# The end of a mixture-of-experts kernel: turning the output inside PSUM and storing it from two queues

## The diff under test

The sum of the first seven experts (`acc`) and the weighted output of the last (`part`) are turned by plain products with the identity. They add up in one PSUM bank, so that VectorE adds `base` once instead of twice. All eight tiles of `acc` are turned after the last chunk's products; before, four of them were turned ahead of those. The tokens are finished in three pieces, four tiles, two and two, in banks 2, 3 and 6. Each piece is stored in two transfers, one issued by SyncE and the other by ScalarE; before, SyncE issued all.

```diff
+LAST_TILES = ((0, 4, 2), (4, 6, 3), (6, 8, 6))
...
-            for half in range(2):
-                h4 = slice(4 * half, 4 * half + 4)
-                sp.wait_ge(s["v_fin"], half + 1)
-                for jp in range(2):
-                    sp.dma_start(outv[jp, :, h4], fin[64 * jp:64 * jp + 64, h4]).then_inc(s["out_done"], 16)
-            sp.wait_ge(s["out_done"], 64)
+            for n, (ta, tb, _) in enumerate(LAST_TILES):
+                sp.wait_ge(s["v_fin"], n + 1)
+                sp.dma_start(outv[0, :, ta:tb], fin[0:64, ta:tb]).then_inc(s["out_done"], 16)
+            sp.wait_ge(s["out_done"], 32 * len(LAST_TILES))
...
+            for n, (ta, tb, _) in enumerate(LAST_TILES):
+                act.wait_ge(s["v_fin"], n + 1)
+                act.dma_start(outv[1, :, ta:tb], fin[64:128, ta:tb]).then_inc(s["out_done"], 16)
...
-            def base_add(half):
...
-                dve.tensor_tensor(base[:, h4], ps[:, 6 + half, :].rearrange("p (t e) -> p t e", e=E), base[:, h4],
-                                  ALU.add).then_inc(s["v_base"], 1)
-
-            def result(half):
...
-            base_add(0)
+            def result(n, tiles, bank):
+
+                t = slice(*tiles)
+                dve.wait_ge(s["v_base"], 2)
+                dve.wait_ge(s["t_fin"], n + 1)
+                dve.tensor_tensor(fin[:, t], ps[:, bank, 0:128 * (t.stop - t.start)].rearrange("p (t e) -> p t e", e=E),
+                                  base[:, t], ALU.add).then_inc(s["v_fin"], 1)
...
-            for half in range(2):
-                cols = slice(512 * half, 512 * half + 512)
-                dve.wait_ge(s["t_down"], LAST + 1 + half)
-                dve.scalar_tensor_tensor(out=part[:, cols], in0=ps[:, 4 + half, :],
+            for n, (ta, tb, bank) in enumerate(LAST_TILES):
+                cols = slice(128 * ta, 128 * tb)
+                dve.wait_ge(s["t_down"], LAST + 1 + ta // 4)
+                dve.scalar_tensor_tensor(out=part[:, cols],
+                                         in0=ps[:, 4 + ta // 4, 128 * (ta % 4):128 * (ta % 4 + tb - ta)],
...
-            result(0)
-            base_add(1)
-            result(1)
+            for n, (ta, tb, bank) in enumerate(LAST_TILES):
+                result(n, (ta, tb), bank)
...
-            def to_tokens(src, half, bank, done):
-
-                for t in range(4 * half, 4 * half + 4):
-                    m = pe.transpose(ps[:, bank, token_tile(t)], src[:, 128 * t:128 * t + 128], ident[:])
-                m.then_inc(done, 1)
+            def to_tokens(src, ta, tb, bank):
+
+                for t in range(ta, tb):
+                    m = pe.matmul(ps[:, bank, 128 * (t - ta):128 * (t - ta) + 128], src[:, 128 * t:128 * t + 128],
+                                  ident[:], start=src is acc and t == ta, stop=src is part, skip_group_check=True)
+                return m
...
+            turn(NX * FC - 8, 7)
             pe.wait_ge(s["v_comb_e"], 2 * NX - 2)
-            to_tokens(acc, 0, 6, s["t_acc"])
-            turn(NX * FC - 8, 7)
-            to_tokens(acc, 1, 7, s["t_acc"])
-            for half in range(2):
-                pe.wait_ge(s["v_comb_e"], 2 * NX - 1 + half)
-                to_tokens(part, half, 2 + half, s["t_fin"])
+            for ta, tb, bank in LAST_TILES:
+                to_tokens(acc, ta, tb, bank)
+            for n, (ta, tb, bank) in enumerate(LAST_TILES):
+                pe.wait_ge(s["v_comb_e"], 2 * NX - 1 + n)
+                to_tokens(part, ta, tb, bank).then_inc(s["t_fin"], 1)
```

## The program it belongs to

```python
probs = softmax(flat @ router_w)                      # flat: 1024 x 128
topw, topi = top_k(probs, 2)
combine = sum(one_hot(topi, 8) * topw[..., None], axis=1)
h = silu(einsum('td,edf->tef', flat, w1) + b1)        # 8 experts, 512 hidden
y = einsum('tef,efd->ted', h, w2) + b2
out = einsum('te,ted->td', combine, y)
x = x + res + out                                     # both residuals are in "base"
```

## The kernel as it stood

| what | value |
|---|---|
| median of 3 runs | 161.34 us (158.93 to 163.34) |
| the profiled execution | 159.82 us, span 158.1 us |
| PE busy | 145.1 us (92%) |
| DVE busy | 118.6 us (75%) |
| ACT busy | 104.0 us (66%) |
| DMA rate in the first four of 40 slices | 120, 237, 224, 199 GB/s |
| DMA rate in the last of 40 slices | 133 GB/s |
| DMA rate and share, 154.5 to 158.1 us | 146 GB/s, 0.61 |
| one 128x128 plain fp32 product with the identity (L1239), start to end | 0.275 us |
| the four tiles of `acc` turned ahead of the last products, in the chain of waits | 0.44 us |
| DMA rate while the output is stored, slices of 0.1 us | mostly 165 to 240 GB/s |

### Profiler output for the unedited kernel

The page is one execution under the profiler, slowest core; times in us unless marked ns, Lnnn a source line. Parts: engine busy times, 40 slices in busy tenths (PEclk is TensorE's granted clock), DMA queues, the critical chain, the costliest instruction groups (busy, mean ns, idle before and its releaser), DMA issues.

```text
span 158.1 us, 2783 instructions
## 1 busy us (share of the span) xinstructions
PE 145.1 (92%) x986; PEld 108.6 (69%) x986; DVE 118.6 (75%) x263; ACT 104.0 (66%) x148; POOL 25.5 (16%) x38
## 2 busy tenths in 40 slices
PE   7998899779998999899999899899899899999970
PEld 2567577563485678678888688688688688688850
DVE  6868886999876588656758958948948948948690
ACT  5787767504457879928778678678578578578600
POOL 6300000030640000004405005005005006000000
PEclk9999999996999959999999999999999999999999
DMA  4997200400000000004994400500400000000005
GB/s 120 237 224 199 75 0 4 133 6 0 0 0 2 0 4 0 0 0 141 431 473 158 137 0 0 133 0 0 133 0 0 0 0 0 0 0 4 0 2 133
DMA packets 11541, 10.86 MB, mean 69 GB/s; under 512 B 1749, under 2 KB 10242, under 8 KB 11274
## 3 DMA queue, kind: packets, MB, share of 16 engines
q1 hardware_dynamic: 10474, 10.19, 21.4%
q10 hardware_dynamic: 1056, 0.52, 1.2%
HBM read 10.15 MB, written 0.56 MB: 68 GB/s over the span
## 4 chain that ended last, share of the span: by engine, by line
PE 51%; DVE 22%; ACT 9%; issue 8%; SPq 3%; DMA 3%; DVEq 1%; ACTq 0%
DVE h_lo L903 11%; PE ps L1335 6%; PE ps L1337 6%; PE ps L1336 6%; PE ps L1042 5%; ACT h_hi L537 5%; PE ps L1258 5%; PE ps L1146 5%; PE ps L1259 5%; PE ps L1260 5%; DMA raw<-in_L_ffn_w 3%; DVE part_all L955 3%; DVE cmat L711 2%; ACT h_f L533 2%; PE ps L1224 2%
## 5 line engine op out<-in xcount | busy, mean ns | idle before, releaser
L903 DVE TENSOR_TENSOR h_lo<-h_f,h_hi 128x1024 fp32r<-128x1024 f32 x30 | 43.3, 1447 | 14.1 <-ACT h_hi L537 14.1
L533 ACT ACTIVATE h_f<-ps,b_now 128x1024 f32<-128x1024 f32 x30 | 33.7, 1122 | 22.7 <-PE ps L1260 17.4
L537 ACT ACTIVATE h_hi<-ps,b_now 128x1024 fp32r<-128x1024 f32 x30 | 33.4, 1114 | 0.0
L1335 PE MATMUL ps<-h_hi,w_hi 128*128 128x512 f32 x64 | 26.0, 407 | 1.9 <-DVE h_lo L903 1.9
L346 POOL TENSOR_TENSOR w_lo<-raw,w_hi 128x1024 fp32r<-128x1024 f32 x6 | 15.5, 2580 | 71.6 <-DVE w_hi L724 71.6
L1258 PE MATMUL ps<-n_hi,w_hi 128*128 128x512 f32 x64 | 26.0, 407 | 0.6 <-ACT h_hi L537 0.6
L1259 PE MATMUL ps<-n_hi,w_lo 128*128 128x512 f32 x64 | 25.9, 405 | 0.0
L1260 PE MATMUL ps<-n_lo,w_hi 128*128 128x512 f32 x64 | 25.5, 399 | 0.0
L1337 PE MATMUL ps<-h_lo,w_hi 128*128 128x512 f32 x64 | 25.3, 396 | 0.0
L1336 PE MATMUL ps<-h_hi,w_lo 128*128 128x512 f32 x64 | 25.2, 393 | 0.0
L1335 PEld LDWEIGHTS ps<-h_hi,w_hi 128*128 128x128 f32 x64 | 12.0, 188 | 6.6 <-DVE h_lo L903 4.1
(11 more groups left out here) (185 smaller groups left out, 186.5 us busy)
## 6 DMA issues: line engine op xcount, KB each, us to landing
raw<-in_L_ffn_w SPq DMA_DIRECT2D x16, 256.0 KB, 3.3
comb_all<-comb_dram SPq DMA_DIRECT2D x1, 3072.0 KB, 11.7
comb_all<-comb_dram SPq DMA_DIRECT2D x1, 1024.0 KB, 4.7
comb_all<-in_ctx ACTq DMA_DIRECT2D x2, 256.0 KB, 5.0
comb_all<-in_x SPq DMA_DIRECT2D x2, 256.0 KB, 4.2
x<-in_x SPq DMA_DIRECT2D x2, 256.0 KB, 5.2
out<-y SPq DMA_DIRECT2D x4, 128.0 KB, 2.5
onw<-n_L_xattn_outnorm_weight SPq DMA_DIRECT2D x1, 64.0 KB, 3.5
```

Of the source, the lines that this page charges most:

```text
L533: act.activation(h_f[:, g % 2, :], src, ACT.Silu, bias=bias)
L537: act.activation(h_hi[:, g % 4, :], src, ACT.Silu, bias=bias).then_inc(s["a_hi"], 1)
L903: dve.tensor_tensor(h_lo[:, g % 4, :], h_f[:, g % 2, :], h_hi[:, g % 4, :].bitcast(F32), ALU.subtract).then_inc(s["v_lo"], 1)
L1335: pe.matmul(o, hi, h_hi[:, g % 4, cols], start=(c == 0), stop=False)
```

## Forecast, written ahead of the run

Only the last eight microseconds change, bound by the chain from TensorE's last products through turned tiles, VectorE adds and output transfers. Issues gave 0.65 us, a rate limit 0.1 to 0.3; taking 0.5 us gave 160.7 us, range 158.8 to 162.3.

## On the chip

Run time went up by 1.3%.

The changed kernel takes 161.79 us (median of 6 runs, 160.33 to 162.86), the kernel before 160.51 us (6 runs, 158.93 to 163.34). The ratio is 1.0126, with a 95% interval of 1.0068 to 1.0183: 2.0 us slower, between 1.1 and 2.9. It is larger than the quotient of the two medians because it leaves out the executions of either kernel that fell into a slower state. The profiled execution of after took 160.33 us, with a span of 158.6.

What follows compares the result with a forecast made beforehand.

Steps and rivals of the forecast that it cites:

- What a tile costs: Turning tiles at the end: plain fp32 product 0.89/8 = 0.11 us, transpose 1.54/12 = 0.13 us, so the new form costs nothing.
- When the first result is ready: After the last products end at 151.06: sum tiles to about 152.0 us, last expert's to 152.5, first result 152.55 to 153.25.
- The second add: VectorE's second add of the expert sum to the base, 0.69 us, was said to lie on the chain of waits.
- The place of the eight tiles: Eight sum tiles now stand between last products and first result; four moved behind, so the last products end 0.44 us sooner.
- The quarters: VectorE's finishing adds: some 0.42 us each by the 0.69 us of a half; last result at about 154.1 instead of 154.49.
- The stores: Output transfers on two queues: last issue at 154.55 instead of 155.2, 0.65 us sooner; if rate limits, 0.1 to 0.3 us.
- The way to slower: Plain products at the end don't overlap weight loads, 0.27 us each; sixteen cost 4.4 us instead of about 2; about 162.5 us.

## Afterwards

### Why the prediction was wrong

The forecast was 160.7 us and no change that counts, with a range of 158.8 to 162.3. The kernel took 161.79 us, inside the range, but it became slower by a ratio of 1.0126 (1.0068 to 1.0183) instead of faster by 0.3%. That the time lies in the range owes more to its width, 3.5 us, than to the reasoning. In the stretch that the change touches, the forecast was a gain of 0.5 us on 7.04 us, so 6.5; it took 8.31. The forecast of 160.7 is 0.5 us below the mean of the three times known then, 161.2 us; from their median of 161.34 the same gain gives 160.8.

**The main cause: a plain fp32 product takes two TensorE passes where the transpose takes one.** The sixteen tiles (eight of the expert sum, eight of the last expert) went from 16 instructions to 32, each moving the chain of waits by 0.11 us. From the end of the last expert's products to the end of the span, with the tiles turned ahead of them added, the kernel took 8.31 us instead of 7.04. With plain products put alone into the kernel before, everything else as it was, that stretch took 8.38 us. With the rest of the change and transposes it took 6.70 us. Part of the loss has another cause: the first result began 1.72 us later behind the last products than before, and plain products alone account for 1.36 of that. The other 0.36 us, a wait of VectorE behind products that had ended, came only in kernels that add up in PSUM; its cause stays open.

1. *What a tile costs.* This is the step that failed. The prediction took 0.89 us for eight products with the identity from the chain of waits of the kernel before, so 0.11 us each, and a transpose as 1.54/12 = 0.13 us; so it put the cost of the new form at nothing. But the row's "x8" counts instructions, and they were four tiles: the program calls that line once for each of eight tiles, and the trace lists 16. So the plain product costs 0.22 us, and the 0.275 us given for one "start to end" is one of its two instructions. The transpose costs 0.11 us, as the 1.54 us have a wait of 0.24 in them. The Trainium skill, FP8 and Floating Point Precision, TensorE Precision Notes, says that true fp32 goes through the array in four passes, high and low parts by each other. The traces have only two instructions for a plain product, so they don't show four by count; they show that the plain product is twice the transpose.

2. *When the first result is ready.* The prediction had it 1.5 us behind the last products: eight tiles of the sum and four of the last expert at 0.11 to 0.13 us. It began 3.14 us behind them (153.43 - 150.29), for twelve tiles of two instructions and the unexplained 0.36 us. VectorE, which the change had freed of two adds of 0.69 us, sat idle for 2.20 us of that. The adds that were taken away were real, and the first did go from in front of the weighting; but up to the first result TensorE set the pace. The second add was put on the path too: before, SyncE was busy with its second store to 154.52 us and issued the third at 154.56, so that add held it back by 0.04 us at most.

3. *The place of the eight tiles* cost nothing. With four of them turned ahead of the last products again, the stretch took 8.32 us against 8.31.

4. *The quarters.* The duration was right: an add of 128x256 took 0.415 us, predicted 0.42. But adds in a row overlap, and each moved the chain by 0.33 us.

5. *The stores.* The prediction took 0.5 us for what comes behind the first result, between 0.65 if the issues bound the stores and 0.1 to 0.3 if the rate did. That part shrank by 0.45 us, so the size was about right. The split was not: with two queues put alone into the kernel before, the gain was 0.21 us, as ScalarE's stores landed 3.0 us after their issue instead of 2.5; with the quarters as well it was 0.34 us. The Trainium skill, DMA: Bandwidth & Descriptors, Issuing engines are not separate DMA queues, says that transfers from several engines run on the same 16 DMA engines and save only the time to initiate them. The trace with two queues alone agrees: the last issue starts 0.7 us sooner, and half a microsecond of that returns in the landing. The prediction also spaced the issues by their duration, 0.62 us; in the traces they follow one another at 0.66 to 0.71 on SyncE and up to 0.88 on ScalarE.

6. *The way to slower* that the prediction named was the right part of the kernel for a wrong reason. It had weight loads that don't overlap and 4.4 us for sixteen products. The loads overlapped (192 ns each, at 0.11 us of chain per instruction in spite of it), and the sixteen took 3.59 us.

So the first result came 1.72 us later, 1.34 us of it for twelve more instructions of 0.112 us ahead of it, and the rest of the way became 0.45 us shorter: 1.27 us lost. The body of the kernel has no part in this: its length changes by over 2 us between traces with the granted clock (0.74 to 1.00 in the window from 36 to 46 us), in kernels that are the same there.

### What to carry to other kernels

Letting PSUM add up two turned operands saves a VectorE add, here 0.69 us for four tiles, but gives up the transpose: eight more instructions of 0.11 us for these four tiles of both operands, 0.9 us. By these numbers it can pay only where VectorE ends last and TensorE has time to spare, which no run here shows. Nor is an add on the path because the chain of waits lists it: removing the second one here was worth about 0.1 us, as the issues of the stores came out at nearly the same time. Before pricing an operation from a row of the trace, compare its count with the calls in the program: a plain fp32 product is there twice. Look also for waits inside a merged row: 1.54 us for twelve transposes had 0.24 us of waiting in it. And where executions differ by more than the change, compare the stretch that it touches from a fixed event in each trace, and the whole times at an equal granted clock.

### What the runs showed of the hardware

- A fp32 transpose of 128x128 and each half of a plain fp32 product of that size have the same duration in the trace (0.27 us) and the same pace (0.11 us); the product is two of them.
- Two queues at once carried the output of the changed kernel faster at their peak, with up to 308 GB/s in slices of after against mostly 165 to 240 before, but began slower; columns are 40 slices from 153.0 to 158.6 us:

```profile
GB/s 0 0 0 0 0 0 0 0 0 59 0 0 0 0 0 0 0 37 176 190 154 128 135 194 304 278 263 278 307 278 264 293 308 161 0 0 0 59 0 0
```

  By their times of issue, the slices of 128 to 190 GB/s are those of the two stores of 128 KB, and the faster ones have the stores of 64 KB as well. Why the pair is slow at first wasn't tried.
- Where products added up in PSUM, VectorE's add of the first piece began 0.46 us behind the last product that it needed, in both traces, and 0.11 us behind it in the four traces without. The cause wasn't tried.
- With TensorE busy for 95% or more, its granted clock between 36 and 60 us was below 1.00 in four of the six traces and 1.00 throughout in two, in kernels that are the same there. Over all executions, 0.01 of mean clock goes with 0.97 us of 160.
